# k's constant rows by DMA from a block of ones, and the output bias by one-row matmuls, in a hybrid block on 8 cores

### What does this kernel compute?

```python
x = x + attn_a(layernorm(x), wq, wk_a, wk_b, wv_a, wv_b, wo)   # x: 8 x 1024 x 256
x = x + ffn(layernorm(x), Win, bin_, W1, b1, W2, b2, Wout, bout)
x = x + attn_b(layernorm(x), ...)                              # selective scan
x = x + ffn(layernorm(x), Win, bin_, W1, b1, W2, b2, Wout, bout)

def attn_a(x, wq, wk_a, wk_b, wv_a, wv_b, wo):                 # 16 heads of 16
    q, k, v = x @ wq.T, x @ wk_a.T @ wk_b.T, x @ wv_a.T @ wv_b.T
    q, k = rope(q), rope(k)
    return (softmax(q @ k.T / 4) @ v) @ wo.T

def ffn(x, Win, bin_, W1, b1, W2, b2, Wout, bout):             # M = 64, INNER = 16
    s = einsum('btd,dm->btm', x, Win) + bin_
    h = relu(s[..., None] * W1 + b1)
    g = einsum('btmh,mh->btm', h, W2) + b2
    return einsum('btm,md->btd', g, Wout) + bout
```

### Which lines change?

The constant rows of k: GpSimd sets a block of 32 x 512 ones at its very start, and SyncE copies it by two DMAs into the rows of k, all groups and heads at once, after the attention's weights and ahead of the constants' loads. The first copy covers three rows, where the memset covered 32. GpSimd's two memsets of k go.

The output bias: bout is loaded as one row and not spread over 128 partitions. GpSimd's four additions go; TensorE adds the bias to the banks of the output by eight matmuls of a row of ones against the bias row, six of them ahead of the pile of hidden units and two behind its first matmul. The output's matmuls then accumulate onto them.

```diff
--- before.py
+++ after.py
@@ -140,7 +140,8 @@
         self.w1, self.b1, self.w2 = (sb(n, [P, INNER]) for n in ("w1", "b1", "w2"))
         self.w2_diag = sb("w2_diag", [P, len(PE_WEIGHS), P])
         self.wout = [sb(f"wout{h}", [P, D]) for h in range(2)]
-        self.bout = sb("bout", [P, D])
+        self.bout = sb("bout", [1, D])
+        self.ones = sb("ones", [1, P])
 
         self.x_w, self.dt_w = sb("x_w", [P, CB, DI]), sb("dt_w", [P, CB, DI])
         self.bc_w = sb("bc_w", [P, CB, 2 * NS])
@@ -158,7 +159,7 @@
             (self.conv_w, "conv_w"), (self.out_w, "out_wT"))]
         pairs.append((self.a[:, :, :], w["a_log"].rearrange("p (g q) -> p g q", q=NS // QS)))
         pairs += [(t[:, :], w[n]) for t, n in ((self.dt_b, "dt_b"), (self.conv_b, "conv_b"), (self.skip, "d_skip"))]
-        pairs.append((self.bout[:, :], w["bout"].rearrange("(o c) -> o c", o=1).to_broadcast([P, D])))
+        pairs.append((self.bout[:, :], w["bout"].rearrange("(o c) -> o c", o=1)))
         for h in range(2):
             rows = slice(h * M, (h + 1) * M)
             pairs += [(t[rows, :], w[n]) for t, n in ((self.w1, "w1"), (self.b1, "b1"), (self.w2, "w2"),
@@ -224,6 +225,7 @@
         q_lo = [st.sb(f"q_lo{g}", [LO_ROWS, GH, HALF], BF16) for g in range(NG)]
         q_hi = st.sb("q_hi", [P, NG, GH, HALF], BF16)
         k = st.sb("k", [P, NG, GH, T], BF16)
+        edge = st.sb("edge", [32, HALF], BF16)
         maxima = [st.sb(f"maxima{i}", [P, 32]) for i in range(2)]
         maxT = [st.sb(f"maxT{i}", [P, 32]) for i in range(2)]
         max_rest = st.sb("max_rest", [P, 32])
@@ -243,7 +245,7 @@
         ident_ready = st.sem("ident_ready")
         pads_ready = st.sem("pads_ready")
         q_edges_ready = st.sem("q_edges_ready")
-        k_edges_ready = st.sem("k_edges_ready")
+        edge_ready, k_edges_loaded = st.sem("edge_ready"), st.sem("k_edges_loaded")
         v_ones_ready = st.sem("v_ones_ready")
         turned = st.sem("turned")
         turned_copied = st.sem("turned_copied")
@@ -293,6 +295,11 @@
             sp.dma_start(wkvaT[:, :, :], w["wkv_aT"].rearrange("(a p) c -> p a c", p=P)).then_inc(weights, 16)
             sp.wait_ge(pads_ready, 1)
             sp.dma_start(wvbT[LAT:P, :], w["wv_bT"]).then_inc(weights, 16)
+            sp.wait_ge(edge_ready, 1)
+            for first, rows, cols in ((MAIN + REST, LO_ROWS - MAIN - REST, KEYS[0]), (HI_MAX, MAIN - HI_MAX, KEYS[1])):
+                sp.dma_start(k[first:first + rows, :, :, cols].rearrange("p g h t -> p (g h) t"),
+                             edge[0:rows, :].unsqueeze(1).to_broadcast([rows, NG * GH, HALF]))\
+                    .then_inc(k_edges_loaded, 16)
             const.load(sp, w, const_loaded)
 
             def store_part(n, slot, stored):
@@ -341,7 +348,7 @@
                 sp.dma_start(q_hi[HI_MAX:HI_MAX + 3, group_of(j), :, :], source).then_inc(max_loaded[j % 2], 16)
 
             sp.wait_ge(q_edges_ready, 1)
-            sp.wait_ge(k_edges_ready, 2)
+            sp.wait_ge(k_edges_loaded, 16 * 2)
 
             for f in range(CB):
                 nq, nk = both = (2 * f, 2 * f + 1)
@@ -385,6 +392,8 @@
 
         @block.gpsimd
         def _(pool):
+            nc.gpsimd.memset(edge[:, :], 1.0).then_inc(edge_ready, 1)
+            nc.gpsimd.memset(const.ones[:, :], 1.0)
             for h in range(2):
                 nc.gpsimd.memset(const.wout[h][:, :], 0.0)
             nc.gpsimd.memset(wvbT[:, :], 0.0)
@@ -397,12 +406,6 @@
             pool.wait_ge(zeroed, 2)
             for h in range(2):
                 norm.roots(nc, pool, h)
-
-            pool.wait_ge(norm.rstd_ready, 2)
-            nc.gpsimd.memset(k[MAIN + REST:P, :, :, 0:HALF], 1.0).then_inc(k_edges_ready, 1)
-            pool.wait_ge(k_edges_ready, 1)
-            nc.gpsimd.memset(k[HI_MAX:MAIN, :, :, HALF:T], 1.0).then_inc(k_edges_ready, 1)
-            pool.wait_ge(k_edges_ready, 2)
 
             for n in range(len(QK)):
 
@@ -760,7 +763,6 @@
         copied_last = st.sem("copied_last")
         units_ready = st.sem("units_ready")
         s_ready = st.sem("s_ready")
-        biased = st.sem("biased")
         relu_ready = st.sem("relu_ready")
         summed = st.sem("summed")
         piled = st.sem("piled")
@@ -797,12 +799,6 @@
         def _(pool):
             for h in range(2):
                 norm.roots(nc, pool, h)
-            for n in range(4):
-
-                pool.wait_ge(norm.xn_ready, 2 * (n + 1))
-                tiles = x[:, 2 * n:2 * n + 2, :]
-                nc.gpsimd.tensor_tensor(tiles, tiles, const.bout[:, :].unsqueeze(1).to_broadcast([P, 2, D]),
-                                        ALU.add).then_inc(biased, 1)
             for n in range(len(POOL_MAKES)):
                 make_unit(nc.gpsimd, pool, POOL_MAKES, n)
 
@@ -851,7 +847,6 @@
             dve.wait_ge(piled, len(PILE))
             nc.vector.tensor_tensor(g[:, :], g[:, :], psG, ALU.add).then_inc(summed, 1)
             for n in range(4):
-                dve.wait_ge(biased, n + 1)
                 dve.wait_ge(out_ready, n + 1)
                 tiles = x[:, 2 * n:2 * n + 2, :]
                 nc.vector.tensor_tensor(tiles, tiles, two_tiles(psOut[n // 2], n % 2), ALU.add).then_inc(x_ready, 1)
@@ -907,7 +902,18 @@
                     mm = nc.tensor.matmul(psU[h * M:(h + 1) * M, 0:HALF], const.win[:, c, :],
                                           xnT[:, c, h * HALF:(h + 1) * HALF], start=c == 0, stop=c == CB - 1)
             mm.then_inc(units_ready, 1)
+            def bias(n, t):
+                nc.tensor.matmul(psOut[n][:, t * D:(t + 1) * D], const.ones[:, :], const.bout[:, :],
+                                 start=t % 2 == 0, stop=False)
+
+            pe.wait_ge(added, 2 * len(halves))
+            for n, t in ((1, 0), (1, 1), (1, 2), (1, 3), (0, 2), (0, 3)):
+                bias(n, t)
             for n, j in enumerate(PILE):
+                if n == 1:
+                    pe.wait_ge(s_ready, 1)
+                    for t in range(2):
+                        bias(0, t)
                 if j in PE_WEIGHS:
                     pe.wait_ge(relu_ready, j + 1)
                     weight, terms = const.w2_diag[:, PE_WEIGHS.index(j), :], hidden[j % RELUS]
@@ -916,13 +922,11 @@
                     pe.wait_ge(unit_made[units], units.index(j) + 1)
                     weight, terms = const.ident[:, :], made[units][units.index(j) % MADE]
                 nc.tensor.matmul(psG, weight, terms[:, :], start=n == 0, stop=n == len(PILE) - 1).then_inc(piled, 1)
-            pe.wait_ge(s_ready, 1)
-            pe.wait_ge(added, 2 * len(halves))
             pe.wait_ge(summed, len(DVE_SUMS) + 1)
             for n in range(2):
                 for t in range(HT):
                     mm = nc.tensor.matmul(psOut[n][:, t * D:(t + 1) * D], g[:, t * P:(t + 1) * P],
-                                          const.wout[n][:, :], start=True, stop=True)
+                                          const.wout[n][:, :], start=False, stop=t % 2 == 1)
                     if t % 2 == 1:
                         mm.then_inc(out_ready, 1)
```

### What did one profiled run look like?

The page is one execution under the profiler, slowest core; times in us unless marked ns, Lnnn a source line. Parts: engine busy times, 40 slices in busy tenths (PEclk is TensorE's granted clock), DMA queues, the critical chain, the costliest instruction groups (busy, mean ns, idle before and its releaser), DMA issues. The chain is left out here.

```text
span 605.4 us, 7053 instructions; the slowest of 8 cores (588.3 to 605.4 us)
## 1 busy us (share of the span) xinstructions
PE 466.1 (77%) x2236; PEld 187.9 (31%) x2236; DVE 454.9 (75%) x523; ACT 383.4 (63%) x774; POOL 259.4 (43%) x243
## 2 busy tenths in 40 slices
PE   1394579999999999987758536787768869887576
PEld 1242012222222222215334313443334435443333
DVE  5954977787777888338674337879999999999566
ACT  1122036667767787970526479999999999985033
POOL 4722010000210210002610257878887899997261
PEclk9986558888888999998799568979989699999669
DMA  8116756203022000000000450334320320000002
GB/s 223 39 48 185 201 132 134 69 6 70 8 69 57 16 22 13 13 14 0 0 1 16 103 110 21 67 88 73 88 74 14 87 74 14 2 2 0 0 1 69
DMA packets 30948, 33.63 MB, mean 56 GB/s; under 512 B 8240, under 2 KB 21360, under 8 KB 30912
## 3 DMA queue, kind: packets, MB, share of 16 engines
q1 hardware_dynamic: 30912, 33.19, 22.7%
HBM read 23.04 MB, written 7.24 MB: 50 GB/s over the span
## 5 line engine op out<-in xcount | busy, mean ns | idle before, releaser
L600 ACT ACTIVATE attn_probs<-attn_p 128x512 f32<-128x512 f32 x256 | 133.1, 621 | 75.4 <-PE attn_p L690 53.2
L514 DVE TENSOR_REDUCE attn_maxima<-attn_p 128x1 f32<-128x1024 f32 x128 | 150.0, 1218 | 39.3 <-PE attn_p L678 38.7
L1107 POOL TENSOR_TENSOR scan_hc<-scan_h,scan_cq 128x512 f32<-128x512 f32 x96 | 121.5, 1276 | 25.1 <-DVE scan_h L1164 23.7
L1465 PE MATMUL scan_in<-const_ident,scan_inT 128*128 128x128 f32 x512 | 89.7, 307 | 54.7 <-DVE scan_h L1164 39.2
L1317 ACT ACTIVATE scan_decay<-scan_dtq,const_a 128x512 f32<-128x512 f32 x128 | 92.4, 723 | 11.3 <-DVE scan_h L1164 9.1
L1465 PEld LDWEIGHTS scan_in<-const_ident,scan_inT 128*128 128x128 f32 x512 | 62.4, 155 | 116.0 <-DVE scan_h L1164 73.7
L1164 DVE TENSOR_TENSOR_SCAN scan_h<-scan_decay,scan_in 128x512 f32<-128x512 f32 x64 | 75.3, 1207 | 15.4 <-ACT scan_decay L1317 12.1
L1305 ACT ACTIVATE scan_inT<-scan_dtxT,scan_bT 128x256 f32<-128x256 f32 (+1 forms) x180 | 76.8, 461 | 1.8 <-PE scan_in L1465 1.6
L1164 DVE TENSOR_TENSOR_SCAN scan_h<-scan_decay,scan_carry,scan_in 128x512 f32<-128x512 f32 x64 | 77.8, 1263 | 0.0
L704 PE MATMUL attn_p<-attn_probs,attn_v 128*32 128x512 f32 x512 | 75.3, 663 | 0.9 <-ACT attn_probs L600 0.8
L676 PE MATMUL attn_p<-attn_k,attn_q_lo 64*128 64x512 bf16 x128 | 58.3, 457 | 17.6 <-DVE attn_maxima L514 11.1
(11 more groups left out here) (182 smaller groups left out, 624.5 us busy)
## 6 DMA issues: line engine op xcount, KB each, us to landing
scan_dtq<-dt_rows SPq DMA_DIRECT2D x28, 256.0 KB, 5.7
qk_parts<-attn_parts SPq DMA_DIRECT2D x16, 256.0 KB
attn_q_lo<-qk_parts SPq DMA_DIRECT2D x24, 128.0 KB, 3.4
attn_q_hi<-qk_parts SPq DMA_DIRECT2D x24, 128.0 KB, 4.3
attn_k<-qk_parts SPq DMA_DIRECT2D x24, 128.0 KB, 5.8
scan_cq<-c_rows SPq DMA_DIRECT2D x8, 256.0 KB, 7.2
dt_rows<-scan_dt SPq DMA_DIRECT2D x7, 256.0 KB, 2.0
const_x<-x SPq DMA_DIRECT2D x2, 512.0 KB, 6.4
```

The lines of the kernel that those rows point to most:

```text
L514: nc.vector.tensor_reduce(maxima[i][:, c:c + 1], psM[m % 2][:, :], AX.X, ALU.max, negate=True)\
L600: nc.scalar.activation(probs[s % 2][:, h, :], psT[BANK[GH * s + h]], ACT.Exp, scale=SCALE)\
L1107: nc.gpsimd.tensor_tensor(hc[n % NHC][:, :], h[:, n % NH, :], cq[:, quad_of(n), span_of(chunk_of(n))], ALU.mult).then_inc(pool_weighed, 1)
L1465: tr = nc.tensor.transpose(bank(psI, n % NI)[:, t * P:(t + 1) * P], inT[:, m % 2, t, member, :, :].rearrange("p s c -> p (s c)"), const.id ...
```

### How fast was the old version?

| | us |
| --- | --- |
| time, median of 3 runs (lowest, highest) | 607.36 (606.79, 609.61) |
| time of the profiled execution | 607.17 |
| its span, slowest core (core 3) | 605.4 |
| spans of the other cores | 588.3 to 604.2 |
| PE busy | 466.1 (77%) |
| DVE busy | 454.9 (75%) |
| ACT busy | 383.4 (63%) |
| POOL busy | 259.4 (43%) |

### What was predicted before the run?

The prediction took one dependent line, with VectorE's row scaling ending last, to bound the start and both FFN normalizations. From 607.4 us it subtracted 13.4 and 4.8, giving 589.2; it predicted 589 us, range 581 to 594.

### Did it help?

The kernel now needs 3.4% less time.

| | before | changed |
| --- | --- | --- |
| first measurement, median of 4 runs (us) | 608.49 | 589.12 (588.47 to 589.56) |
| ratio, 95% interval | | 0.9655 (0.9594 to 0.9716) |
| measured again beside each other (us) | 596.49 | 584.04 (583.35 to 584.41) |
| ratio, 95% interval | | 0.979 (0.977 to 0.9811) |

The change makes the kernel faster. The two ratios differ because in the first profile of the kernel before two cores took 186 us for the attention's main stage where the other six took 172.4, and such runs are left out of the second ratio (not of the medians beside it).

The account below looks back on a forecast made before the run.

Parts of the forecast that it names:

- the term for the FFNs: In both FFNs: without GpSimd's bias additions 2.4 us reach the end, twice, 4.8 us, with no cost for bias matmuls.
- The main cause: At the start: GpSimd's memsets of k shut VectorE out; its second four tiles fall from 14.74 to 1.35 us, gaining 13.4.
- The slack ahead of the first store: At the start: two new DMAs may add 2 us of issuing; little slack but enough before q's first store at 25.0 us.
- The gain in the FFNs ahead of the bias matmuls: In each FFN's normalization: VectorE's second four tiles fall from 4.22 to 1.35 us; 2.4 of 2.87 us reach the end.
- I count nothing for them: Before each FFN's pile: bias matmuls of about 0.25 us; six fill TensorE's 1.63 us wait, two delay only a waiting pile.
- The half of the change that was to give 4.8 us: In the two FFNs: moving the output bias from GpSimd to TensorE gains 2.4 us in each.
- the forecast's sum of 18.2 us: Over the whole kernel: 13.4 us gained at the start and 4.8 us in the two FFNs.

Follow-up runs that it names:

- k alone: The changed kernel with the output bias back on GpSimd, so only k's constant rows go by DMA: 581.58 us against 594.51, ratio 0.9785.
- bias alone: The changed kernel with GpSimd's two memsets of k back and the two DMAs gone: 595.88 us against 594.51, ratio 1.0022.

### Why the time came out in the range, and which steps were wrong

The forecast was 589 us from 607.4, as 13.4 us gained at the start and 2.4 us in each of the two FFNs. The time measured, 589.12 us, lies on it, but that is luck: the term for the FFNs had the wrong sign, and a disturbed base hid it.

**The main cause was right.** The forecast read the long row of VectorE's scaling at the start (14.74 us for four tiles that take 1.35) as GpSimd's memsets shutting VectorE out. With the constant rows of k by DMA and nothing else changed, these tiles took 1.38 us, the first scores came at 42.5 us and not at 56.8, and the kernel took 581.58 us against 594.51, ratio 0.9785. The whole change, measured again, has 0.979. With the memsets kept and only the bias changed, the tiles took 14.74 us again. So the memsets of k are the whole of the net gain of 12.5 us; their own is 12.9. The trace has them side by side: two of the four scalings, each of 256 columns, took 7.09 us, one beside each memset (6.92 and 6.95 us), and the other two 0.40, against a median of 0.41. By what means GpSimd holds VectorE up there, no run shows.

**The slack ahead of the first store was used up, but the gain stayed.** It was said that the two new DMAs would take 2 us of issuing and leave little slack, but enough, ahead of the first store, due at 25.0 us. They took 1.66 us, and the store's data were ready at 25.03 us, but it went out at 26.20, right behind the last constant load: there was no slack, and 1.2 us of waiting. The first scores still came 14.3 us earlier, where 13.4 were said, and the gain stayed through the attention, whose main stage took 172.1 us against 172.4.

**The gain in the FFNs ahead of the bias matmuls was a little larger than said.** Without GpSimd's additions VectorE's scaling of the second four tiles fell from 4.22 to 1.38 us, and the stretch up to the FFN's first product became 3.2 us shorter in each FFN (14.7 to 11.5 and 24.2 to 21.0), where 2.4 were said. With no bias at all the kernel took 573.12 us, 8.5 less than with GpSimd's additions.

**"I count nothing for them" is the step that failed.** This was said of the bias matmuls, sixteen in all, eight in each FFN, six of which were to fit into a wait of TensorE of 1.63 us. What the runs showed in its place is that they cost 9.5 us by the medians of the stages behind the first products, mostly through TensorE's clock. Two things were wrong with the step, one of size and one of kind.

The size: they were priced at about 0.25 us each, from a row of eight records with 1.97 us, read as eight matmuls. An f32 matmul leaves two records here (six bias matmuls stand as twelve), so the row held four, and one costs about 0.48 us: six took 2.85 us at a granted clock of 1.00 and the two later ones 1.13, 4.0 us in each FFN and not 2. That alone does little: in the kernel before, the pile of hidden units, which TensorE sums there, waits 1.63 us for its first unit and 0.75 us for a later one, and where the clock stayed at 1.00 the stretch behind the first FFN's first product took 17.8 us against 16.9.

The kind: with the one-row matmuls the granted clock fell though TensorE was busy without a gap. Core 3 in the second measurement has 6.00 us busy of 6.00 at a clock of 0.51, behind 2.85 and 1.66 us of one-row matmuls with one full matmul of 1.12 us between them. On six of its eight cores the stretch took 19.5 to 22.7 us (21.1 in the median of all eight), and in the second FFN 24.4 us against 19.1, in the median; there the granted clock stood at 0.50 and not at 1.00, for 3.4 us on one core and 6.8 to 10.3 on the others, and the pile's matmuls took 1.9 to 2.1 us and not 1.0 to 1.1. In the three profiles with one-row matmuls in these places it fell to 0.50 in 22 of 24 first FFNs and in all 24 second ones; with the matmuls over 128 rows, in none of 16. Three runs show that the one-row matmuls bring this about. With them taken out (and the bias missing) the stretches were 16.9 and 19.0 us, and the kernel took 573.12 us, where the changed kernel took 584.04. With six of the eight moved to where TensorE sits idle ahead of its transposes, they were 16.8 and 19.2 us in the median, though the clock still fell to 0.50 on two cores in the second FFN, and it took 577.56. And with the same sixteen matmuls in the same places, but over 128 rows of the bias against 1/128, they were 17.1 and 19.4 us, the clock stood at 1.00, and the kernel took 574.30 us against 594.92, ratio 0.9657. So neither TensorE's time nor its density was the main trouble, but that its work used one row.

With the bias change alone, the memsets kept, the kernel took 595.88 us against 594.51, ratio 1.0022 (1.0005 to 1.0039). The half of the change that was to give 4.8 us gives nothing: by the medians 5.9 us are gained ahead of the first products and 9.2 lost behind them, and the time of the slowest core rises by about 1 us. Over all rows, the same half is worth about 7 us (574.30 against 581.58 with k's rows alone changed, two measurements with 594.9 and 594.5 us for the kernel before).

**The base hid it.** The 607.4 us from which the forecast subtracted had two cores with 186 us in the attention's main stage, where the others took 172.4; their granted clock was 0.86 there and not 1.00. That is 11 to 13 us above the 594.5 to 596.5 us that the kernel before takes without it. The 589.12 us of the changed kernel are themselves 5 us above its later 584.04, with a granted clock of 0.81 on all eight cores in parts of the first FFN and the scan. The two disturbances leave 7 us too much in the difference of 19.4 us, and that gave what the FFNs did not. From the undisturbed base the forecast's sum of 18.2 us would have given 576 to 578 us, and the changed kernel took 584.04.

**What stays open** is why the clock fell on six cores and not on the other two with the same instructions, and what set the clock of 0.81. In the first profile of the changed kernel the scan took 221.8 us against 218.9, at a granted clock of 0.83 over the whole of it (median of the cores); in the second it took 220.0 at 0.88, as in the kernel before, and the 1 us that is left was not followed.

### What carries over to other kernels?

Look for an instruction whose duration varies widely within its line's group (0.38 to 7.09 us here): a memset or an addition on GpSimd beside VectorE's scalings holds them up, here by 13.4 us at the start and 2.8 us in an FFN, and a DMA from a small block of constants does the memset's work off that path, here for 1.66 us of SyncE's issuing. Where work moves to TensorE, price it by matmuls and not by records, and try a one-row sum spread over all rows when other matmuls come behind it: here that gave a ratio of 0.9657, where the one row gave 0.979. Compare stage by stage and core by core, the granted clock included, before a difference is credited to a change: two cores at a lower clock in the base were worth 11 to 13 us here, as much as the whole change.

### What did the runs show of the hardware?

- A matmul over one row took as long as one over 128, both at a granted clock of 1.00: 1 x 128 against 1 x 256 f32 took 0.48 us (six in 2.85 us), 128 x 128 against 128 x 256 the same (six in 2.86 us).
- During or right behind such one-row matmuls TensorE's granted clock fell to 0.50 though the engine is shown as busy: 6.00 us busy of 6.00 at a granted clock of 0.51 behind 4.5 us of one-row matmuls with one full matmul between them, against 1.00 behind the same over 128 rows. In the changed kernel measured again it fell on six of eight cores in the first FFN and on all eight in the second, for 3.4 to 10.3 us. What it is in a one-row matmul that lowers the clock, no run shows.
- A third granted clock, 0.81, came and went with the measurement and not with the kernel: on two cores of the kernel before in the attention (0.81 from 96 to 196 us, 1.00 behind it), where the stage took 186 us against 172.4, and on all eight cores of the changed kernel's first profile, where sixteen records of output matmuls took 4.49 us against 3.72. The two cores (2 and 3) were of die 0 (cores 0 to 3), whose other two stood at 1.00 from 95 to 230 us.
- Beside each of GpSimd's two bf16 memsets of 32 x 8192 (6.92 and 6.95 us) a scaling of 256 columns on VectorE took 7.09 us, against 0.41 in the median. The four scalings took 1.38 us with the memsets gone (k alone) and 14.74 us with them back (bias alone).
